# Storing the up projection's activations with a tile's eight rows innermost in a two-layer gated attention and expert kernel

## The diff under test

In `h_all` a tile's 512 columns were ordered as four row pairs, 64 features, two rows of the pair (m, c, k). They are now ordered as 64 features, four row pairs, two rows (c, m, k). The writer and both readers follow. For one feature, the router's moving operand was runs of two adjacent floats, 128 floats apart; it is now runs of eight adjacent floats, one run a tile. The down stage's stationary operand, 64 features of one row, had a float out of every two; it now has one out of every eight. GELU's writes have the same two spacings. The number of instructions and their sizes are the same.

```diff
         by_token = lambda ap: ap.rearrange("p (m c k) -> p m k c", c=64, k=2)
+        h_token = lambda ap: ap.rearrange("p (c m k) -> p m k c", c=64, k=2)
...
                     act.wait_ge(hb_ready, t + 1)
-                    act.activation(by_token(h_all[:, t * 512:(t + 1) * 512]),
+                    act.activation(h_token(h_all[:, t * 512:(t + 1) * 512]),
                                    hb_in(t).rearrange("p (m k c) -> p m k c", k=2, c=64), ACT.Gelu
                                    ).then_inc(h_ready, 1)
...
             pe.wait_ge(h_ready, TILES)
             pe.wait_ge(wd_in, 16 * 16)
-            hp = by_token(h_all)
+            hp = h_all[:, :].rearrange("p (t c m) -> p c t m", c=64, m=8)
             for c in range(0, 64, 2):
                 for x in range(2):
                     for half in range(2):
                         rows = slice(64 * x, 64 * x + 64)
-                        ins = pe.matmul(banks[64 * half:64 * half + 64, 4 + x, 0:256].rearrange("p (m k) -> p m k", k=2),
-                                        wd_s[rows, (c + half) * 64:(c + half + 1) * 64], hp[rows, :, :, c + half],
+                        ins = pe.matmul(banks[64 * half:64 * half + 64, 4 + x, 0:256].rearrange("p (t m) -> p t m", m=8),
+                                        wd_s[rows, (c + half) * 64:(c + half + 1) * 64], hp[rows, c + half, :, :],
                                         start=(c == 0), stop=(c == 62))
...
                     for t2 in range(2):
                         t = 2 * T + t2
-                        ht = by_token(h_all[:, t * 512:(t + 1) * 512])
+                        ht = h_token(h_all[:, t * 512:(t + 1) * 512])
```

## What the kernel has to compute

```python
def kmoe(x_flat, W_router, A, B, scale, bias, d_in1, d_in2, d_out1, d_out2, top_k):
    logits = x_flat @ W_router.T
    vals, idx = jax.lax.top_k(logits, top_k)
    probs = jax.nn.softmax(vals, axis=-1)
    xs = x_flat.reshape(-1, d_in1, d_in2)
    Ag = A[idx]
    Bg = B[idx]
    Y = jnp.einsum('nkoi,nij,nkpj->nkop', Ag, xs, Bg)
    out = jnp.einsum('nkop,nk->nop', Y, probs).reshape(-1, d_out1 * d_out2)
    return out * scale + bias
...
h = kmoe(x_flat, W_up, A_up, B_up, scale_up, bias_up, D1, D2, F1, F2, TOP_K)
h = jax.nn.gelu(h, approximate=False)
y = kmoe(h, W_down, A_down, B_down, scale_down, bias_down, F1, F2, D1, D2, TOP_K)
```

## Where the time went without the edit

| what | before |
|---|---|
| median of three runs (lowest, highest) | 455.57 us (453.21, 456.04) |
| the profiled execution: its own time | 455.78 us |
| its span in the trace | 454.0 us |
| TensorE matmul busy | 379.6 us (84%) |
| VectorE busy | 309.8 us (68%) |
| ScalarE busy | 254.8 us (56%) |
| granted TensorE clock, mean | 0.955 of full |

### Profiler output for the unedited kernel

How to read it: one execution, slowest core, us unless ns; L and a number is a source line. 1 busy time by engine, 2 the same in 40 slices (tenths; PEclk the granted TensorE clock), 3 DMA queues, 4 the chain that set the end, 5 groups by cost and what they waited for, 6 DMA issues and landing times.

```text
span 454.0 us, 18953 instructions
## 1 busy us (share of the span) xinstructions
PE 379.6 (84%) x8234; PEld 302.5 (67%) x8234; DVE 309.8 (68%) x944; ACT 254.8 (56%) x466; POOL 160.4 (35%) x241
## 2 busy tenths in 40 slices
PE   0997898889988877897787877769988599999996
PEld 0765666779978877565676766657665365777654
DVE  2579999666677777645544556646895888888853
ACT  2496733256677876783342433366885466765541
POOL 7228574700044442310010111333445065444444
PEclk9799999779999999998998999989998689999999
DMA  7970211000022332003000000004100000000001
GB/s 207 210 195 7 48 25 25 1 1 4 6 61 76 98 96 62 3 10 86 3 5 5 4 4 4 4 3 126 38 1 1 1 3 23 25 23 25 24 28 44
DMA packets 22611, 18.35 MB, mean 40 GB/s; under 512 B 2080, under 2 KB 18848, under 8 KB 22528
## 3 DMA queue, kind: packets, MB, share of 16 engines
q1 hardware_dynamic: 22528, 17.14, 14.0%
HBM read 13.47 MB, written 2.10 MB: 34 GB/s over the span
## 4 chain that ended last, share of the span: by engine, by line
PE 65%; DVE 19%; issue 9%; ACT 4%; DMA 2%; SPq 1%; POOL 0%; DVEq 0%; ACTq 0%; POOLq 0%
PE banks L1352 6%; PE banks L1537 5%; PE banks L1518 5%; PE banks L1462 5%; PE banks L1370 5%; PE banks L1432 5%; PE banks L1484 4%; PE banks L1383 4%; PE banks L1334 3%; PE banks L1335 3%; PE banks L1163 3%; DVE region_a L1012 3%; PE banks L1267 2%; PE banks L1274 2%; DVE x_res L861 2%
## 5 line engine op out<-in xcount | busy, mean ns | idle before, releaser
L537 ACT ACTIVATE region_a<-banks 128x1024 f32<-128x1024 f32 (+2 forms) x49 | 38.7, 806 | 30.2 <-PE banks L1432 19.1
L511 POOL TENSOR_TENSOR region_a<-region_h 128x512 f32<-128x512 f32 x32 | 39.7, 1271 | 40.9 <-DVE region_h L1121 40.9
L537 ACT ACTIVATE region_h<-banks 128x512 f32<-128x512 f32 (+2 forms) x40 | 30.4, 775 | 33.5 <-PE banks L1163 16.4
L491 POOL COPY region_r<-region_x 32x256 f32<-32x256 f32 x64 | 25.3, 395 | 66.0 <-PE banks L1352 63.0
L520 POOL TENSOR_TENSOR x_res<-x_res,w_att 128x128 f32<-128x128 f32 x32 | 14.0, 459 | 89.3 <-DVE w_att L1033 89.3
L1025 DVE COPY region_t<-banks 64x1024 f32<-64x1024 f32 x16 | 19.6, 1228 | 37.2 <-PE banks L1484 35.9
L1432 PE MATMUL banks<-shared,region_r 128*64 128x128 bf16 x1024 | 34.6, 224 | 5.7 <-issue 3.1
L537 ACT ACTIVATE region_t<-banks 64x1024 f32<-64x1024 f32 x16 | 16.3, 1018 | 40.1 <-PE banks L1484 37.1
L1352 PE MATMUL banks<-region_h,region_r 64*64 64x64 f32 x1024 | 37.5, 217 | 0.9 <-issue 0.9
L1370 PE MATMUL banks<-region_r,region_a 64*64 64x64 f32 x1024 | 29.0, 225 | 10.2 <-issue 10.2
L1432 PEld LDWEIGHTS banks<-shared,region_r 128*64 128x64 bf16 x1024 | 30.5, 112 | 9.0 <-issue 4.3
(11 more groups left out here) (212 smaller groups left out, 917.0 us busy)
## 6 DMA issues: line engine op xcount, KB each, us to landing
x_res<-in_x SPq DMA_DIRECT2D x8, 256.0 KB, 8.7
region_h<-in_ctx SPq DMA_DIRECT2D x8, 256.0 KB, 4.8
region_a<-in_w_down_router SPq DMA_DIRECT2D x16, 128.0 KB, 2.9
region_t<-in_ctx SPq DMA_DIRECT2D x8, 256.0 KB, 3.9
out_x<-x_res SPq DMA_DIRECT2D x8, 256.0 KB, 2.3
region_t<-region_h SPq DMA_DIRECT2D x12, 128.0 KB, 2.4
region_t<-in_a_down SPq DMA_DIRECT2D x8, 128.0 KB, 2.8
region_t<-in_b_down SPq DMA_DIRECT2D x8, 128.0 KB, 2.9
```

Source lines behind the costliest of these rows:

```text
L491: pool.tensor_copy(dst, src).then_inc(xbd_pool, 1)
L511: pool.tensor_tensor(h_s(k)[:, part], h1_s[:, part], h2_s[:, part], ALU.add).then_inc(ff["h"], 1)
L537: return act.activation(dst, src, ACT.Copy)
```

## A guess before measuring

TensorE was taken to set the end at both places, the router's matmuls and the down stage's first product. 455.6 - 2.5 (router) + 8.5 (down stage) = 461.6 us; predicted 461.5, range 451.5 to 474 us.

## On the chip

The kernel now needs 1.8% more time.

The changed kernel takes 462.23 us (median of 4 runs, 460.3 to 465.72) beside 455.81 us for the kernel before; the ratio is 1.0178, with a 95% interval of 1.0132 to 1.0225, so it is slower by 8.1 us (6.0 to 10.3). The profiled execution took 462.64 us, with a span of 460.9 us.

The account below looks back on a forecast made before the run.

Parts of the forecast that it names:

- The router gains, but at most 2.6 us reach the end: Router's matmuls: from 18.66 to an estimated 14 to 16 us; ScalarE had waited only 2.6 us for them, 2.5 counted.
- the bound: Router: at most 2.6 us of its gain reach the end, ScalarE's earlier wait for these matmuls.
- A spaced weight load costs about what a spaced moving operand costs: Down stage's first product: 49 ns more a record, 0.8 us for 64 records on four quarters, about 12.5 us in 16 steps.
- the 49 ns between the two: Up router's spaced records, 125 ns each, against 76 ns in each half read contiguously; taken as the spacing's cost per record.
- Part of it hides behind earlier matmuls and waits for VectorE: Down stage: of about 12.5 us more for the first product, part hides and 8.5 us count in the time.
- The 4 us of hiding: Down stage: the part between the product's added 12.5 us and the 8.5 us counted, behind earlier matmuls and VectorE waits.
- GELU's writes should stay as long, and ScalarE has room there: GELU's writes into the activations: same length expected, with spare time on ScalarE; no term in the sum.
- The rival, 453 us: Down stage: weights load ahead, a stationary operand's spacing costs nothing, only the router's gain is left; no separate chance given.

## Review

### Why the prediction was right, and where it was not

The time, 462.2 us beside a forecast of 461.5, and the direction were right. The closeness is in part luck: the forecast was a change of +6.0 us, the measured ratio gives +8.1 (6.0 to 10.3), and two of its terms came near without reasons that the runs bear out, as told below. The main cause is the stationary operand of the down stage's first product: read at one float out of eight, its weight-load records took 215 ns instead of 135, and that alone made the kernel 1.0162 times as long (1.0111 to 1.0213), 7.4 us, of the whole change's 1.0178. With that operand alone put back the changed kernel took 0.9955 (0.9917 to 0.9992) of the time before.

- **The router gains, but at most 2.6 us reach the end, because ScalarE is busy splitting the weights until then: right in its mechanism.** The router's records went from 451 to 376 ns, and the copy of the logits came 15.8 us after the router's start instead of 18.7, right behind the last split. That is 2.9 us, and nearly 4 beside two other traces with the old router, so the bound, read from one trace, was a little low. In the changed kernel the router itself ended within 0.1 us of the split; with the router alone changed it ended 1.6 us ahead in one trace, and the copy still waited for the split. In another trace TensorE's gaps made the router the later one. The timings bear the size out less well: changed alone, the router was worth 6.0 us in one measurement and 1.7 in another; together with the slower GELU writes, 2.1.
- **A spaced weight load costs about what a spaced moving operand costs, 0.8 us for the 64 records of a step, 12.5 us in all: right in kind, a little small.** A step's product went from 1.3 to 2.2 us on average, 13.8 us in the chain. The size came from one line of the up router, whose moving operand had the same spacing and whose matmuls ran one after another in one half of the array, beside a line with both halves in use. No run shows that the 49 ns between the two were the spacing's, so that they came near the 54 ns measured for a record in each quarter (13.8 us over 256) is partly luck.
- **Part of it hides behind earlier matmuls and waits for VectorE; 8.5 us count: the size held, the place was mostly wrong.** The 4 us of hiding were not worked out from any row. In the traces the down stage grew by 7.2 us; by the timings the operand was worth 7.4 us alone and 10 inside the changed kernel. Of the 13.8 us, 2.4 took the place of a wait for VectorE's copy, but 6.5 took the place of gaps in which TensorE waited for nothing that the profile shows. The forecast hadn't looked at those gaps, though they were 7.5 us of that stage's chain. What they are isn't shown; that they shrank with the product's growth is: they were about 1 us in all three traces with the wider spacing, and 7.5 to 10 us in the five with the old one.
- **GELU's writes should stay as long, and ScalarE has room there: the first half was wrong.** They went from 670 to 1142 ns. The second half kept the forecast whole: with the writes alone changed, ScalarE's wait for VectorE fell from 13.2 to 3.1 us and the time was 0.9992 of before (0.9954 to 1.0029).
- **The rival, 453 us, in which spaced loads cost nothing, was refuted** by the records of 215 ns and by the 7.4 us that the operand cost alone. But its time was about right for a kernel without that cost: 455.0 us.

Each changed alone, the operand (+7.4 us), the writes (-0.4) and the router (-6.0, or -1.7 the second time) add up to +1.0 or +5.3 us, and the whole change to 8.1 (6.0 to 10.3). With some 2 us either way on each, the upper sum agrees with the whole and the lower one doesn't; why the router's first measurement gave so much isn't explained.

### What to carry to other kernels

A layout that makes runs for one reader makes gaps for another: before moving the rows inside, list every instruction that reads or writes the tensor, with the distance between its neighbouring elements, and price each by the chain of waits. Here the reader that gained brought only 2.9 us in the trace before another engine's work set the time, and the reader that lost stood 16 times on the chain. The stationary operand's spacing belongs in that list: in these matmuls of 64 columns it added 13.8 us to the chain and, changed alone, 7.4 us to the time.

### What the runs showed of the hardware that was not expected

- The cost of spacing came all at once between two and four floats: weight loads of 64 fp32 columns took 135, 213 and 215 ns at spacings of 2, 4 and 8 floats (and 138 for the router's loads of neighbouring floats), and ScalarE's writes of 512 fp32 elements 670, 1128 and 1142 ns.
- The router's fp32 matmul of 256 moving columns took 451 ns a record with runs of two floats, and 376 with runs of four and of eight.
- One and the same up stage took 57.3 us in one trace and 60.0 in another. A difference of 3 us between two single traces is thus no finding in this kernel; a record's median is: for unchanged instructions it was the same in these traces within 1 ns (218 for the down stage's first product, 451 for the router, 670 or 671 for GELU).
